# One reciprocal for two softmax units, three last relus on ScalarE and GpSimd, low halves on GpSimd, and a new order of the work

## The diff under test

The reciprocal is taken for two units at once, after the second one's exponential. In the last step the relu and its addition are taken out of the diffusion job: for rows 0, 1 and 2 ScalarE does the relu and GpSimd the addition, for row 3 VectorE does both, and the row statistics are a job of their own. The low halves of the hop weights (`setup_hop0`, `setup_hop12`) and of the transposed x of the second graph (`x_split` in FIRST) move from VectorE to GpSimd. EARLY goes from 40 to 32. All places and lags are new.

```diff
-EARLY = 40
+EARLY = 32
+SETUPS_LOW_ON_POOL = ("setup_hop0", "setup_hop12")
+LIFT_ON_ACT = (0, 1, 2)
...
+    def low_on_pool(self, name):
+        return name == "x_split" and self.layer0
...
-            def invert_sum(s, back, u):
+            def invert_sums(s, back, u):
 
                 i = u % STATS
                 exp_written.wait(dve, s, u + 1, back=back)
-                nc.vector.reciprocal(row_inv[:, i:i + 1], row_sum[:, i:i + 1]).then_inc(inv_written.sem, 1)
+                nc.vector.reciprocal(row_inv[:, i - 1:i + 1], row_sum[:, i - 1:i + 1]).then_inc(inv_written.sem, 1)
...
-                inv_written.wait(pool, s, u + 1, back=back)
+                inv_written.wait(pool, s, u // 2 + 1, back=back)
...
+                elif name == "lift1":
+                    if index in LIFT_ON_ACT:
+                        hops_summed.wait(act, s, index + 1)
+                        rows = y_of[s][:, index, :]
+                        nc.scalar.activation(rows, rows, ACT.Relu).then_inc(relu_written, 1)
...
+                    elif name == "lift1" and index in LIFT_ON_ACT:
+                        pool.wait_ge(relu_written, index + 1)
+                        rows = y_of[s][:, index, :]
+                        nc.gpsimd.tensor_tensor(rows, rows, x1_of[s][:, index, :], ALU.add).then_inc(last_lifted[index], 1)
...
+                elif name == "lift1":
+                    if index not in LIFT_ON_ACT:
+                        lift(s, index, last_lifted[index])
+                elif name == "stats1":
+                    dve.wait_ge(last_lifted[index], 1)
+                    nc.vector.bn_stats(stats1[s][:, index, :], y_of[s][:, index, :]).then_inc(stats1_written.sem, 1)
...
+                    elif name == "x_split" and plan.low_on_pool(name):
+                        x_low(pool, nc.gpsimd, plan, s, index).then_inc(x_low_written, 1)
+                    elif name in SETUPS_LOW_ON_POOL:
+                        setup_low(pool, nc.gpsimd, plan, name, index)
```

The places at the start and at the end of the program, which decide what TensorE and VectorE take up next there:

```diff
 BEFORE_JOBS = [
-    (14.392, "mask_rows", 0, 5.078), (17.614, "query", 0, 7.147), (26.24, "key", 0, 2.102)]
+    (19.71, "mask_rows", 0, 4.406), (22.859, "key", 0, 4.683), (25.329, "query", 0, 4.621)]
 FIRST_JOBS = [
-    (0.146, "key", 1, 0.558), (2.421, "query", 1, 1.158), (4.675, "key", 2, 1.753), (4.784, "query", 2, 1.892),
+    (0.492, "query", 1, 2.517), (3.374, "key", 1, 0.449), (4.487, "query", 2, 2.541),
...
 UNITS_FIRST = [
-    (0.581, "score", 0), (0.798, "score", 2), (0.884, "max", 0), (1.025, "max", 1), (2.389, "max", 2),
+    (0.251, "score", 0), (0.298, "score", 2), (0.385, "max", 0), (0.47, "max", 1), (0.995, "max", 2),
...
 LAST_JOBS = [
...
-    (27.213, "diffuse1", 1, 2.138), (28.671, "diffuse1", 2, 1.088), (31.068, "diffuse1", 3, 0.697)]
+    (25.986, "diffuse1", 1, 1.981), (27.5, "diffuse1", 2, 0.573), (28.193, "diffuse1", 3, 0.681)]
 LAST_SIDE = [
...
-    (30.004, "late_normalize1", 3), (30.537, "normalize1", 0), (30.635, "moments1", 1), (30.796, "normalize1", 1),
-    (31.215, "moments1", 2), (31.577, "normalize1", 2), (31.766, "moments1", 3), (31.817, "normalize1", 3)]
+    (26.834, "hop1_split", 3), (26.851, "late_moments1", 2), (26.967, "late_moments1", 3), (27.811, "lift1", 0),
+    (28.049, "lift1", 1), (28.365, "late_normalize1", 2), (28.384, "lift1", 2), (28.416, "stats1", 0),
+    (28.825, "late_normalize1", 3), (28.877, "moments1", 0), (28.988, "stats1", 1), (29.017, "stats1", 2),
+    (29.023, "normalize1", 0), (29.396, "moments1", 1), (29.521, "lift1", 3), (29.792, "moments1", 2),
+    (30.17, "normalize1", 1), (30.423, "stats1", 3), (31.157, "moments1", 3), (31.711, "normalize1", 2),
+    (31.831, "normalize1", 3)]
```

More of the change, by code:

```diff
@@ L44 @@
-    (5.34, "value", 0, 3.094), (6.909, "value", 1, 1.715), (9.204, "value", 2, 1.526), (9.726, "value", 3, 1.478),
-    (11.986, "att_product", 0, 0.355), (13.746, "query", 3, 2.761), (18.432, "key", 3, 3.943),
-    (25.847, "query", 0, 1.797), (26.771, "key", 0, 2.358)]
+    (0.492, "query", 1, 2.517), (3.374, "key", 1, 0.449), (4.487, "query", 2, 2.541),
+    (6.03, "att_product", 0, 0.321), (6.79, "key", 2, 0.664), (7.691, "value", 0, 0.671), (8.499, "value", 1, 2.614),
+    (10.343, "value", 2, 1.998), (11.765, "value", 3, 1.267), (16.872, "key", 3, 2.692), (19.756, "query", 3, 2.598),
@@ L48 @@
+    (24.903, "query", 0, 2.789), (28.974, "key", 0, 2.142)]
 FIRST_SIDE = [
[L49 to L57, removed]
-SECOND_JOBS = [
[L60 to L65, removed]
@@ L67 @@
-SECOND_SIDE = [
[L68 to L79, removed]
@@ L109 @@
-UNITS_FIRST = [
-    (0.581, "score", 0), (0.798, "score", 2), (0.884, "max", 0), (1.025, "max", 1), (2.389, "max", 2),
[L111 to L115, removed]
@@ L117 @@
-UNITS_SECOND = [
-    (1.134, "score", 0), (1.254, "score", 2), (2.191, "max", 0), (2.349, "max", 1), (3.092, "exp", 0),
-    (3.288, "inverse", 0), (3.331, "max", 2), (3.361, "max", 3), (3.502, "exp", 1), (4.24, "scale", 0),
-    (4.411, "inverse", 1), (5.156, "exp", 2), (5.523, "exp", 3), (5.956, "scale", 1), (5.97, "inverse", 2),
-    (5.975, "inverse", 3), (5.996, "turn", 0), (6.547, "turn", 1), (6.995, "scale", 2), (7, "scale", 3),
-    (7.246, "take", 0), (7.319, "take", 1), (8.52, "turn", 2), (8.851, "turn", 3), (9.367, "take", 2),
-    (9.921, "take", 3)]
+    (0.045, "edge_exp", 0), (1.138, "weights", 2), (1.281, "weights", 3), (1.406, "edge_sum", 0),
@@ new lines @@
+    (2.28, "pair_masks", 0), (4.165, "edge_mask", 0), (4.882, "weights", 4), (7.363, "edge_exp", 1),
+    (7.376, "edge_exp", 2), (7.969, "edge_mask", 1), (8.548, "edge_sum", 1), (8.811, "edge_mask", 2),
+    (9.957, "edge_sum", 2), (10.193, "edge_mask", 3), (11.013, "edge_exp", 3), (11.113, "edge_sum", 3),
+    (14.162, "hop_constants", 0), (15.017, "setup_hop12", 0), (16.39, "setup_hop0", 0), (18.287, "setup_hop12", 1),
+    (19.394, "setup_hop0", 1), (20.044, "head_split", 0), (20.156, "keep_value", 0), (20.669, "add_bias", 0),
@@ new lines @@
+    (21.154, "add_bias", 1), (21.494, "setup_out", 0), (24.194, "x_split", 0), (24.421, "setup_out", 1),
+    (24.684, "x_split", 1), (24.9, "head_split", 1), (25.23, "pair_masks", 4), (26.632, "setup_out", 2),
+    (28.06, "setup_out", 3), (29.476, "add_bias", 2), (31.089, "add_bias", 3)]
+SECOND_JOBS = [
+    (2.819, "query", 1, 0.49), (2.95, "value", 0, 1.122), (3.444, "key", 1, 0.92), (6.695, "query", 2, 1.367),
+    (7.048, "key", 2, 0.971), (7.326, "out_product", 0, 0.764), (9.421, "out_product", 1, 1.23),
+    (10.982, "value", 1, 0.256), (11.135, "value", 2, 1.332), (12.708, "value", 3, 0.204),
+    (13.121, "x1_transpose", 0, 1.644), (13.242, "x1_transpose", 1, 1.601), (17.076, "hop0", 0, 2.288),
+    (18.576, "hop0", 1, 1.185), (19.202, "hop0", 2, 1.256), (20.047, "hop0", 3, 0.55),
+    (20.885, "source_score", 0, 0.27), (21.688, "key", 3, 2.279), (22.377, "query", 3, 1.214)]
@@ new lines @@
+SECOND_SIDE = [
+    (2.274, "head_split", 2), (2.289, "edge_exp", 0), (3.224, "edge_sum", 0), (3.604, "edge_mask", 0),
+    (4.134, "edge_exp", 1), (5.444, "edge_sum", 1), (6.868, "head_split", 3), (7.051, "edge_mask", 1),
+    (7.551, "edge_sum", 2), (8.345, "edge_exp", 2), (8.608, "stats0", 0), (8.73, "edge_mask", 2),
+    (9.421, "moments0", 0), (10.596, "edge_sum", 3), (10.907, "stats0", 1), (11.107, "edge_exp", 3),
+    (11.269, "edge_mask", 3), (11.906, "moments0", 1), (12.551, "normalize0", 0), (13.394, "normalize0", 1),
+    (15.973, "keep_value", 0), (18.061, "head_split", 0), (19.416, "add_bias", 0), (21.239, "alpha_mult", 0),
+    (21.848, "edge_score", 0), (22.073, "edge_score", 1), (22.131, "add_bias", 1), (22.256, "alpha_exp", 0),
+    (22.444, "alpha_exp", 1), (23.096, "alpha_split", 0), (23.167, "edge_score", 2), (23.469, "add_bias", 2),
+    (23.537, "edge_score", 3), (24.424, "head_split", 1), (24.838, "alpha_mult", 1), (24.913, "alpha_exp", 2),
+    (25.482, "add_bias", 3), (26.446, "alpha_split", 1), (26.65, "alpha_mult", 2), (27.68, "alpha_split", 2),
+    (27.874, "alpha_low", 0), (28.229, "alpha_exp", 3), (29.601, "alpha_low", 1), (30.157, "alpha_low", 2),
+    (31.073, "alpha_mult", 3), (31.261, "alpha_low", 3), (31.493, "alpha_split", 3)]
@@ new lines @@
+LAST_JOBS = [
+    (0.015, "late_hop12", 0, 0.221), (0.907, "late_hop12", 1, 0.243), (1.941, "late_hop12", 2, 2.813),
+    (3.783, "late_hop12", 3, 3.893), (5.358, "out_product", 0, 0.19), (6.085, "out_product", 1, 1.919),
[9 rows of a table added]
+LAST_SIDE = [
+    (1.259, "head_split", 2), (5.5, "head_half", 0), (5.527, "head_half", 1), (6.721, "stats0", 0),
+    (7.221, "moments0", 0), (8.443, "normalize0", 0), (9.272, "stats0", 1), (9.463, "moments0", 1),
+    (11.079, "normalize0", 1), (11.537, "late_hop1_split", 0), (11.548, "late_hop1_split", 1),
+    (15.088, "alpha_exp", 0), (15.492, "alpha_exp", 1), (16.091, "alpha_mult", 0), (16.824, "edge_score", 0),
+    (16.97, "late_normalize1", 0), (17.585, "alpha_split", 0), (17.694, "late_moments1", 0),
```

(113 more changed lines are left out.)

30 lines of the change are left out of this document (2 added, 28 removed), and 20 rows, old and new, of tables (LAST_JOBS, LAST_SIDE).

## The computation

```python
# layer 0: attention over the 512 nodes of a graph, 8 heads of 64
qkv = (x @ W_qkv)
attn = softmax(q @ k.T * scale) * 0.33 + 0.33 * adj + 0.33 * exp(-adj)
x = layernorm(x + (attn @ v) @ W_out + b_out)
# layer 1: diffusion, K = 3
alpha = adj * exp(leaky_relu(sj + si + ab))          # scores from x @ Wv + bv
transition = alpha / (alpha.sum(-1) + 1e-12)
H = x @ Wk[0] + bk[0] + (T @ x) @ Wk[1] + bk[1] + (T @ T @ x) @ Wk[2] + bk[2]   # T = transition
out = layernorm(x + relu(H))
```

## Baseline

| | |
|---|---|
| median of 3 runs | 197.58 us (197.49 to 198.01) |
| the profiled execution's own time | 196.99 us |
| its span, slowest core (of 8: 194.4 to 195.3) | 195.3 us |
| TensorE (PE) busy | 185.2 us, 95% |
| VectorE (DVE) busy | 163.6 us, 84% |
| ScalarE (ACT) busy | 132.7 us, 68% |
| GpSimd (POOL) busy | 84.0 us, 43% |
| granted TensorE clock, mean by core | 0.984 to 0.988 |
| the reciprocals of the softmax sums (L1142, VectorE) | 64, mean 153 ns, 9.0 us |
| chain of work that ended last | PE 93%, DVE 5%, POOL 1%, issue 1% |
| TensorE's waits in all | 1.4 us for the identity, 0.5 us for a low half |

### Profiler output for the unedited kernel

The page is one execution under the profiler, slowest core; times in us unless marked ns, Lnnn a source line. Parts: engine busy times, 40 slices in busy tenths (PEclk is TensorE's granted clock), DMA queues, the critical chain, the costliest instruction groups (busy, mean ns, idle before and its releaser), DMA issues.

```text
span 195.3 us, 4005 instructions; the slowest of 8 cores (194.4 to 195.3 us)
## 1 busy us (share of the span) xinstructions
PE 185.2 (95%) x1330; PEld 149.7 (77%) x1330; DVE 163.6 (84%) x535; ACT 132.7 (68%) x291; POOL 84.0 (43%) x97
## 2 busy tenths in 40 slices
PE   7999999999999999999999999999999999999830
PEld 7876779767677778687968787676879999989820
DVE  0539999999999998789999999998673889896893
ACT  3589999778968999494789648998623150672522
POOL 1235966263226227433463424699500300566323
PEclk9999999999999999999999999999999999999995
DMA  4998992000000000000003000000000000000033
GB/s 147 251 328 242 142 316 85 3 0 0 3 2 0 3 0 0 2 7 0 0 3 107 0 2 3 0 0 3 0 0 3 2 0 3 0 2 0 3 107 107
DMA packets 8422, 9.17 MB, mean 47 GB/s; under 512 B 1361, under 2 KB 7122, under 8 KB 8402
## 3 DMA queue, kind: packets, MB, share of 16 engines
q1 hardware_dynamic: 8402, 8.92, 16.2%
HBM read 7.87 MB, written 1.05 MB: 46 GB/s over the span
## 4 chain that ended last, share of the span: by engine, by line
PE 93%; DVE 5%; POOL 1%; issue 1%; POOLq 0%
PE turned_bank L838 15%; PE out_bank L861 14%; PE job_bank L828 13%; PE job_bank L620 12%; PE job_bank L622 11%; PE job_bank L621 11%; PE turned_bank L628 4%; PE job_bank L688 1%; PE job_bank L690 1%; PE job_bank L689 1%; PE job_bank L743 1%; DVE adjacent L1289 1%; PE turned_bank L861 1%; DVE stats L1292 1%; DVE adjacent L1283 1%; PE turned_bank L620 1%
## 5 line engine op out<-in xcount | busy, mean ns | idle before, releaser
L1353 POOL TENSOR_TENSOR probs<-probs,row_inv 128x512 f32<-128x512 f32 x32 | 34.1, 1067 | 42.2 <-DVE row_inv L1142 42.2
L1049 ACT ACTIVATE probs<-probs,exp_bias 128x512 f32<-128x512 f32 x64 | 45.7, 715 | 3.0 <-DVE exp_bias L1133 3.0
L1133 DVE CUSTOM_DVE_ANT_0 probs<-job_bank,column_bias,row_neg_scale 128x512 f32<-128x512 f32 x64 | 46.5, 746 | 0.4 <-issue 0.4
L1151 DVE TENSOR_TENSOR turned<-turned_bank,edge_sent 128x512 f32<-128x512 f32 x64 | 41.9, 680 | 3.1 <-PE turned_bank L838 2.8
L838 PE MATMUL turned_bank<-ident,probs 128*128 128x128 f32 x256 | 34.5, 276 | 0.0
L838 PEld LDWEIGHTS turned_bank<-ident,probs 128*128 128x128 f32 x256 | 28.8, 141 | 7.0 <-issue 5.2
L1057 ACT ACTIVATE probs<-probs,row_inv 128x512 f32<-128x512 f32 x32 | 23.0, 718 | 8.9 <-DVE row_inv L1142 8.8
L861 PE MATMUL out_bank<-turned,value 128*64 128x256 f32 x192 | 22.9, 384 | 0.0
L1334 POOL TENSOR_TENSOR rstd<-var,neg_half 128x1 f32<-128x1 f32 (+1 forms) x12 | 7.9, 656 | 29.2 <-DVE var L1162 29.2
L861 PEld LDWEIGHTS out_bank<-turned,value 128*64 128x64 f32 x192 | 12.9, 136 | 7.7 <-issue 2.3
L530 POOL TENSOR_TENSOR edge<-edge,adjacent 128x512 f32<-128x512 f32 x8 | 10.7, 1346 | 17.1 <-ACT edge L1009 17.1
(11 more groups left out here) (208 smaller groups left out, 471.5 us busy)
## 6 DMA issues: line engine op xcount, KB each, us to landing
adjacent<-in_adj_t_dram SPq DMA_DIRECT2D x4, 512.0 KB, 9.5
x_turned<-in_x_t_dram SPq DMA_DIRECT2D x4, 256.0 KB, 6.5
adjacent<-in_W_qk_dram SPq DMA_DIRECT2D x4, 256.0 KB, 5.7
mix<-in_x_dram SPq DMA_DIRECT2D x2, 512.0 KB, 7.6
edge<-in_W_v_dram SPq DMA_DIRECT2D x1, 512.0 KB, 9.3
hop<-in_L_gnn_W_out_dram SPq DMA_DIRECT2D x1, 512.0 KB, 10.7
out_dram<-y SPq DMA_DIRECT2D x1, 512.0 KB, 3.0
out_dram<-adjacent SPq DMA_DIRECT2D x4, 128.0 KB, 1.7
```

What stands on the lines that cost most here:

```text
L1049: nc.scalar.activation(half, half, ACT.Exp, bias=exp_bias[:, u % STATS:u % STATS + 1], scale=-1.0, accum_out=row_sum[:, i:i + 1]).then_inc ...
L1133: nc.vector.tensor_tensor_reduce(out=unit_probs(s, u), in0=bank[plan.bank["score", u]][:, :], in1=column_bias[:, :], scale=row_neg_scale[: ...
L1151: nc.vector.tensor_tensor(turned[:, u % 2, :, i * P:(i + 1) * P], turned_bank[u % 2][:, :].rearrange("p (j i) -> p j i", j=NT), receivers( ...
L1353: nc.gpsimd.tensor_tensor(half, half, row_inv[:, i:i + 1].broadcast_to([P, N]), ALU.mult).then_inc(probs_written[u % NT].sem, 1)
```

## Timing with the edit

The kernel needs nearly the same time, 0.41% more.

The kernel after takes 198.37 us (median of 20 runs) against 197.64 us for the kernel before (20 runs): a ratio of 1.0041, with a 95% interval of 1.0024 to 1.0059. The change made the kernel 0.4% slower, and the time lies outside the predicted range. In some executions of every kernel the cores of one die or both show a granted clock of about 0.85 and take some 20 us longer; the ratios here leave these out.

The account below looks back on a forecast made before the run. The prediction took TensorE to bound the kernel and subtracted 0.4 us at the start and 1.2 us at the end from 197.58 us, giving 196.0 us, with a range of 194.8 to 197.4 us.

Parts of the forecast that it names:

- The step that failed: 10 to 100 us: 32 fewer reciprocals (4.9 us of VectorE) and moved low halves are off TensorE's path, worth nothing.
- The last ten microseconds: After the last matmul: three relu-additions of 0.42 us leave VectorE's serial work, 1.3 us, counted as 1.2 us gained.
- The start: First 10 us: eight fewer transposes gain 1.0 us, a wait at the first scores costs 0.6 us, net gain 0.4 us.
- The rival in the prediction: Softmax: GpSimd's subtractions delay scalings, first units wait; TensorE standing 0.3 us in ten places gives 199.0 us; slower, chance 0.09.

## Review

### Why the prediction was wrong

**The main cause.** TensorE bounds this kernel, and in the kernel after its last matmul starts 2.0 us later (188.3 against 186.3 us in the middle of the eight cores), while the shorter end gives only 0.9 us back. What remains of the two is 1.1 us in the spans of the cores and 0.7 us in the measured times. Of the 2.0 us, 0.5 are lost at the start, where the first scores now wait for a low half, 1.0 in the long middle, and 0.5 late, where the first transition tile's low half now comes too late. The moved and merged operations are not free: with all of them in the old order the last matmul came 11.9 us later and the kernel was 4.8% slower. The new order takes back 9.9 of those 11.9 us and no more.

**The step that failed.** The prediction said that the paired reciprocals and the low halves moved from VectorE to GpSimd are off TensorE's path, and gave them nothing. It looked at VectorE's busy time, and VectorE did have 3 to 4 us idle in each of the two windows read. But an operation whose busy time is off the path can have its delivery on it. Both parts showed that in the old order:

- With the paired reciprocal alone, TensorE's last matmul came 6.7 us later and the kernel was 2.65% slower, because a first unit's scaling now waits for the second unit's exponential. On one core ScalarE waited 22 us for reciprocals instead of 9, and GpSimd 46 instead of 42. All of the loss, 6 us, lies in the step with both layers.
- With the low halves on GpSimd added, the last matmul came another 5 us later, and TensorE lost 6.1 us more in the first graph's step, where they run. A subtraction takes GpSimd 1.28 us and VectorE 0.69 us. In one place GpSimd stood 1.83 us for a high half, and the addition of adjacency terms behind it came late; VectorE then stood 2.49 us and TensorE 1.52 us. The Trainium skill ("Trainium Architecture — The Big Picture", "The five engines, in one table") puts GpSimd at half of VectorE's speed in streaming elementwise work, and the trace agrees (1.28 against 0.69 us).

In the new order the middle of the program still costs TensorE 1.0 us more than before, spread over many places. With single reciprocals put back in that order TensorE lost 0.4 us more still, so the pairing is not what is left. The low halves were not put back on VectorE in the new order, nor was the new order tried with the old operations. Whether the 1.0 us belongs to the low halves or to the order itself stays open.

**The last ten microseconds: the mechanism held.** The prediction took three relu-additions off VectorE's serial end and counted 1.2 us. It measured 0.9 us on the middle core and 1.1 us from slowest core to slowest core. With only the last relus moved, the kernel took 0.9946 of its time, 1.1 us less, with the interval clear of 1.

**The start: mis-sized, and of the wrong sign.** The prediction gave 1.0 us to eight identity transposes that go and took 0.6 us for a wait at the first scores, 0.4 us net. The wait was foreseen and came as 0.75 us. The first product started only 0.28 us earlier. Together: a loss of 0.5 us, not a gain of 0.4. The 1.0 us was read from the slowest core, where the last eight transposes took 0.9 us and ran past the data. Elsewhere what they left free became a wait for the mask row, which stands ahead of the first product and which the prediction did not weigh: in the kernel after four of eight cores waited 0.3 to 0.6 us for it. With 32 transposes and nothing else changed the last matmul didn't move (186.39 against 186.33 us), but the time, 0.9968 with an interval of 0.9931 to 1.0005, leaves a gain open. What the eight are worth by themselves is not settled.

**A step not foreseen.** Late in the program TensorE now waits for the low half of the first transition tile; this stretch costs 0.5 us that the kernel before didn't lose. With that low half moved ahead, the wait turned into longer ones for the hop rows and TensorE lost 1.3 us there.

**The rival in the prediction**, at 199.0 us with a chance of 0.09 for the slower side, was that GpSimd's subtractions come ahead of its scalings and the first unit waits for the second. Both happen and cost 12 us in the old order. In the kernel after only the subtractions can still be part of the loss, and half of the loss is in two waits that the rival did not name. That its sign was right owes something to luck; that the slower side got 0.09 was an error, since idle time on VectorE and GpSimd says nothing of when a result is needed.

### What to carry to other kernels

Where one engine is busy without a gap, ask of every merged or moved operation when its result is ready and who stands for it, before asking how much busy time it saves: 4.9 us of saved VectorE time cost 6 us of TensorE's until the order was changed around it. Filler work at the start hides waits that differ from core to core (none to 1.3 us for the mask row here), so its worth is read on all cores and not on the slowest alone. In an order this tight, a visible wait of half a microsecond can be the place where another constraint shows; each of the three moves of single jobs that were tried here traded it for a longer wait.

### What the runs showed of the hardware

An early wait can cost more than its length, because TensorE's clock can fall behind it. In the run with the last relus alone, core 2 stood 1.83 us for its first weight, whose DMA came late. These are its windows, and then those of core 1 of the same run, which did not wait:

```profile
9.00:12.00 3.00, 2.13 (x7) 1.76 (x8) 2.07 (x4) 1.95 (x4) 1.27 (x1) 0.83 1.08 319
12.00:16.00 4.00, 4.00 (x17) 3.25 (x17) 1.39 (x2) 2.41 (x5) 0.33 (x1) 0.70 0.77 191
```

```profile
9.00:12.00 3.00, 3.00 (x17) 2.54 (x17) 1.66 (x4) 2.21 (x5) 0.93 (x1) 1.00 1.06 322
12.00:16.00 4.00, 4.00 (x24) 2.76 (x23) 2.59 (x7) 4.00 (x8) 3.44 (x3) 1.00 0.78 237
```

The granted clock, 1.00 on core 1, fell to a mean of 0.83 and 0.70 on core 2. Core 2's matmuls of 512 columns came 0.43 us apart instead of 0.23, which is the lower of the clock's two levels, 1.2 instead of 2.4 GHz. Its span ended 3.1 us after core 1's (196.9 against 193.8 us), and as the slowest core sets the time, one such core is enough. Not every such wait does this: behind 1.56 us at 19.3 us in the kernel after the clock stayed at 1.00, behind waits of 1.4 us at 20 us, with the query projection of pair 1 and its split moved ahead, it fell to 0.50 on three cores of four. The Trainium skill ("TensorE: Matmul & The Clock Gate", "What's actually happening") says that the clock has these two levels and that idleness brings the lower one; the trace agrees.

The second surprise is how far the cores differ at the start. The first matmul after the transposes starts between 7.4 and 8.2 us in the kernel before and between 7.0 and 8.1 us in the kernel after, with eight transposes fewer. Two things set it: when the mask row is cast, which ends between 6.0 and 7.9 us in these two executions, and when the transposes go from 0.21 to 0.11 us apart, which is between 4.5 and 6.2 us before and 5.5 and 6.6 us after, at another time on each core.
